# Moving the split of expert weights from GpSimd to ScalarE and VectorE in a mixture-of-experts kernel

**Profile.** The page is one execution under the profiler, slowest core; times in us unless marked ns, Lnnn a source line. Parts: engine busy times, 40 slices in busy tenths (PEclk is TensorE's granted clock), DMA queues, the critical chain, the costliest instruction groups (busy, mean ns, idle before and its releaser), DMA issues. The chain is left out here.

```text
span 1654.3 us, 29411 instructions
## 1 busy us (share of the span) xinstructions
PE 1359.0 (82%) x9230; PEld 1186.0 (72%) x9231; DVE 1110.9 (67%) x2659; ACT 769.8 (47%) x2068; POOL 748.5 (45%) x651
## 2 busy tenths in 40 slices
PE   3869999999999999995777876898983096997866
PEld 3757888888888888883555665788882096997866
DVE  5479999999999999982455425878865043554433
ACT  2336666666666666662454553333322043553423
POOL 2034444444444444442233345445433886237762
PEclk9979999999999999996788897767775598998987
DMA  4113111111111111102000000000002534223422
GB/s 165 28 42 107 55 54 54 54 54 55 60 55 54 54 54 54 54 10 83 1 1 1 1 1 1 1 1 0 0 1 100 169 116 111 38 45 88 111 61 29
DMA packets 55462, 83.76 MB, mean 51 GB/s; under 512 B 13488, under 2 KB 33392, under 8 KB 53360
## 3 DMA queue, kind: packets, MB, share of 16 engines
q1 hardware_dynamic: 36144, 52.27, 10.0%
q0 software_dynamic: 10176, 26.78, 6.5%
q10 hardware_dynamic: 9088, 4.04, 0.9%
HBM read 51.64 MB, written 31.42 MB: 50 GB/s over the span
## 5 line engine op out<-in xcount | busy, mean ns | idle before, releaser
L379 POOL TENSOR_TENSOR a_K<-a_r 128x512 f32<-128x512 f32 x128 | 174.7, 1365 | 239.5 <-DVE a_r L455 239.5
L27 PE MATMUL a_psK<-a_xh,wkh 128*128 128x256 f32 x512 | 158.8, 310 | 1.4 <-DVE a_xl L436 1.4
L29 PE MATMUL a_psK<-a_xh,wkl 128*128 128x256 f32 x512 | 145.9, 285 | 0.0
L28 PE MATMUL a_psK<-a_xl,wkh 128*128 128x256 f32 x512 | 145.6, 284 | 0.0
L27 PE MATMUL e_ps<-e_xh,e_w1h 128*128 128x256 f32 x336 | 102.1, 304 | 52.6 <-DVE e_xl L2031 52.6
L642 PE MATMUL a_psS<-a_K,a_Q 128*128 128x289 f32 x512 | 138.9, 413 | 2.1 <-POOL a_K L379 2.1
L421 DVE SCALAR_TENSOR_TENSOR a_cen<-a_C,a_mv,gb 128x256 f32<-128x256 f32 x128 | 119.4, 975 | 0.0
L27 PEld LDWEIGHTS a_psK<-a_xh,wkh 128*128 128x128 f32 x512 | 98.6, 192 | 22.6 <-issue 15.6
L642 PEld LDWEIGHTS a_psS<-a_K,a_Q 128*128 128x128 f32 x512 | 92.2, 191 | 26.9 <-POOL a_K L379 4.0
L27 PEld LDWEIGHTS e_ps<-e_xh,e_w1h 128*128 128x128 f32 x336 | 69.6, 207 | 54.3 <-DVE e_xl L2031 54.3
L2039 DVE CAST e_dh<-e_ps 128x512 fp32r<-128x512 f32 x84 | 57.6, 686 | 72.6 <-ACT e_ps L2003 72.2
(11 more groups left out here) (298 smaller groups left out, 4340.6 us busy)
## 6 DMA issues: line engine op xcount, KB each, us to landing
token_rows<-fill SPq DMA_DIRECT2D x16, 1032.0 KB, 4.7
a_C<-in_ctx SPq DMA_DIRECT2D x64, 256.0 KB, 2.6
e_w<-in_e_w POOLq DMA_DIRECT2D x16, 1024.0 KB, 5.8
e_xs<-token_rows SPq DMA_DIRECT2D x22, 258.0 KB, 2.8
a_xt<-tail_values SPq DMA_DIRECT2D x64, 33.0 KB
X<-in_x SPq DMA_DIRECT2D x4, 512.0 KB, 8.0
tail_values<-l_ln SPq DMA_DIRECT2D x64, 32.0 KB, 1.6
out<-X SPq DMA_DIRECT2D x1, 2048.0 KB, 23.2
```

Source lines behind the costliest of these rows:

```text
L27: eng.matmul(out, a[0], b[0], start=start, stop=False)
L28: eng.matmul(out, a[0], b[1], start=False, stop=False)
L29: return eng.matmul(out, a[1], b[0], start=False, stop=stop)
L379: pool.tensor_tensor(K[j % 2][:, 2 * G:2 * G + 2, 0:256], r1[G][:, :, :], r2[G][:, :, :], ALU.add).then_inc(s["keys"], 1)
```

**Starting point.**

| | before |
|---|---|
| median of 3 runs | 1652.42 us (1649.65 to 1652.81) |
| profiled execution | 1656.1 us, span 1654.3 us, mean granted clock 0.881 |
| expert stage, first to last matmul of it | about 1327 to 1642 us of the span |
| TensorE busy, 1418 to 1486 us (one expert of eight units) | 68.0 of 68.0 us, 575 matmuls, granted clock 1.00 |
| TensorE busy, 1364 to 1374 us (an expert change) | 0.77 of 10.0 us, granted clock 0.71 |
| TensorE busy, 1374 to 1378 us (right after it) | 3.15 of 4.0 us, 15 matmuls, granted clock 0.50 |
| GpSimd's four issues of weights before its token scatters | 2.44 us, and 0.31 us until the next |

**Reference program.**

```python
def _token_moe(h, gate_W, gate_b, exp_W1, exp_b1, exp_W2, exp_b2):
    flat = h.reshape(-1, D)
    logits = flat @ gate_W + gate_b
    top_v, top_i = jax.lax.top_k(logits, TOP_K)
    w = jax.nn.softmax(top_v, axis=-1)
    w_full = jnp.zeros((N, NUM_EXPERTS), flat.dtype)
    w_full = w_full.at[jnp.arange(N)[:, None], top_i].add(w)
    out = jnp.zeros_like(flat)
    for e in range(NUM_EXPERTS):
        mid = jax.nn.gelu(flat @ exp_W1[e] + exp_b1[e], approximate=False)
        y_e = mid @ exp_W2[e] + exp_b2[e]
        out = out + w_full[:, e:e + 1] * y_e
    return out.reshape(B, T, D)
```

**Change tried.** GpSimd keeps only the scatters. ScalarE makes the high parts of the next expert's weights and VectorE the low parts, once for each expert, inside its first unit. That first unit is written out ahead of the loop, so every expert has at least two units (the unit table counts 2 and one more for each 256 tokens past 512). SyncE issues the weight loads, ahead of the tokens of the expert that it comes to. ScalarE's `turn_out` stands ahead of its wait for `added`.

```diff
@@ -1721,7 +1721,7 @@
 
 
 UT = 256
-UNITS = 2 * B * L // UT + E
+UNITS = 2 * B * L // UT + 3 * E // 2
 REGION = B * L
 ROWW = D + 2
 DUMP = 256
@@ -1741,7 +1741,7 @@
         work, one, two, lg2, sel, slot, prod = (sb(n, [P, GRP, E]) for n in
                                                 ("work", "one", "two", "lg2", "sel", "slot", "prod"))
         run = [sb(f"run{i}", [P, GRP + 1, E]) for i in range(2)]
-        more = sb("more", [P, E, B * L // UT - 1])
+        more = sb("more", [P, E, B * L // UT - 2])
         units = sb("units", [P, E])
         cumf = [sb(f"cumf{i}", [P, E]) for i in range(2)]
         table = sb("table", [P, 2 * E + 2])
@@ -1821,11 +1821,11 @@
                 link(dve.reduce_sum(posf[:, k, :], prod[:, :, :], AXX))
             link(dve.tensor_copy(pos[:, :, :], posf[:, :, :]))
 
-            nk = B * L // UT - 1
+            nk = B * L // UT - 2
             link(dve.tensor_tensor(more[:, :, :], run[0][:, GRP, :].unsqueeze(2).to_broadcast([P, E, nk]),
-                                   steps[:, :].unsqueeze(1).to_broadcast([P, E, nk]), ALU.is_gt))
+                                   steps[:, 1:].unsqueeze(1).to_broadcast([P, E, nk]), ALU.is_gt))
             link(dve.reduce_sum(units[:, :], more[:, :, :], AXX))
-            link(dve.tensor_scalar(cumf[0][:, :], units[:, :], 1.0, None, ALU.add))
+            link(dve.tensor_scalar(cumf[0][:, :], units[:, :], 2.0, None, ALU.add))
             for i in range(3):
                 a, b, d = cumf[i % 2], cumf[(i + 1) % 2], 1 << i
                 dve.tensor_copy(b[:, 0:d], a[:, 0:d])
@@ -1887,6 +1887,9 @@
 
             return entry(eng, e + E + 2, E * REGION // UT - 1)
 
+        def splits_next(e):
+            return not isinstance(e, int) or e < E - 1
+
         def unit_rows(unit):
             return rows[bass.ds(unit * UT, UT), :].rearrange("(j p) d -> p j d", p=P)
 
@@ -1898,15 +1901,31 @@
             for e in (E - 2, E - 1):
                 expert(e, e % 2, entry(eng, e + 1), entry(eng, e + 2))
 
+        raws, highs, lows = (w1, w2), (w1h, w2h), (w1l, w2l)
+
+        def load_weights(eng, i, e, p):
+            eng.dma_start(raws[i][p][:, :, :], io[("e_w1", "e_w2")[i]][e]).then_inc(w_in[i][p], 16)
+
+        def part(a, i, p, c):
+            half = a[i][p].shape[1] // 2
+            return a[i][p][:, c * half:(c + 1) * half, :]
+
         @block.sync
         def _(sy):
             for d, src in ((bs, "e_b"), (ident, "ident")):
                 sy.dma_start(d[tuple(slice(None) for _ in d.shape)], io[src]).then_inc(s["c_in"], 16)
             sy.dma_start(ln2[:, :, :], io["s_cols"][:, 5:7, :]).then_inc(s["c_in"], 16)
+            for e in range(2):
+                for i in range(2):
+                    load_weights(sy, i, e, e)
             sy.dma_start(out[0:REGION, :].rearrange("(g p) d -> p g d", p=P), X[:, :, :]).then_inc(s["kept"], 16)
 
             def expert(e, p, first, end):
                 shift = shift_of(sy, e)
+                if not isinstance(e, int):
+                    for i in range(2):
+                        sy.wait_ge(s[("w1l", "w2l")[i]], 2 * e + 1)
+                        load_weights(sy, i, e + 2, p)
                 with sy.Fori(first, end) as u:
                     sy.wait_ge(s["turned"], u + 1)
                     sy.dma_start(xs[:, :, :], unit_rows(u + shift)).then_inc(s["x_in"], 16)
@@ -1916,17 +1935,9 @@
             sy.wait_ge(s["turned"], entry(sy, E + 1) + 1)
             sy.dma_start(xs[:, :, :], unit_rows(0)).then_inc(s["x_in"], 16)
 
-        raws, highs, lows = (w1, w2), (w1h, w2h), (w1l, w2l)
-
-        def load_weights(eng, i, e, p):
-            eng.dma_start(raws[i][p][:, :, :], io[("e_w1", "e_w2")[i]][e]).then_inc(w_in[i][p], 16)
-
         @block.gpsimd
         def _(pool):
             pool.memset(nought[:, :], 0.0).then_inc(s["nought"], 1)
-            for e in range(2):
-                for i in range(2):
-                    load_weights(pool, i, e, e)
             pool.wait_ge(keep["filled"], FILLS)
             for g in range(GRP):
                 pool.indirect_dma_start(rows, bass.IndirectOffsetOnAxis(pos[:, 0, g:g + 1], 0),
@@ -1945,40 +1956,13 @@
             pool.wait_ge(s["kept"], 16)
             scatter(lambda j: fill[:, j, D:D + 1].bitcast(U32), lambda j: fill[:, j, 0:D])
             pool.tensor_tensor(gap[:, :], nought[:, :], nought[:, :], ALU.add).then_inc(s["gap"], 1)
-            for n in ("w1l", "w2l"):
-                pool.wait_ge(s[n], 1)
-
-            def split(i, e):
-                p, part = e % 2, raws[i][e % 2].shape[1] // 2
-                pool.wait_ge(w_in[i][p], 16 * (e // 2 + 1))
-                for c in range(2):
-                    r = slice(c * part, (c + 1) * part)
-                    shape = [P, part, raws[i][p].shape[2]]
-                    pool.tensor_tensor(highs[i][p][:, r, :], raws[i][p][:, r, :],
-                                       nought[:, :].unsqueeze(2).to_broadcast(shape), ALU.add).then_inc(s[("w1h", "w2h")[i]], 1)
-                for c in range(2):
-                    r = slice(c * part, (c + 1) * part)
-                    pool.wait_ge(s[("w1h", "w2h")[i]], 2 * e + c)
-                    pool.tensor_tensor(lows[i][p][:, r, :], raws[i][p][:, r, :], highs[i][p][:, r, :].bitcast(F32),
-                                       ALU.subtract).then_inc(s[("w1l", "w2l")[i]], 1)
-
-            for e in range(E):
-                first, end = entry(pool, e + 1), entry(pool, e + 2)
-                for i in range(2):
-                    if e < E - 1:
-                        if i == 0 and e >= 1:
-                            pool.wait_ge(s["down"], first + 1)
-                        split(i, e + 1)
-                    if e < E - 2:
-                        pool.wait_ge(s[("w1l", "w2l")[i]], 2 * e + 1)
-                        load_weights(pool, i, e + 2, e % 2)
-                with pool.Fori(first, end) as u:
-                    pool.wait_ge(s["meta_in"], 16 * u + 16)
-                    pool.wait_ge(s["yr"], 2 * u + 2)
-                    pool.wait_ge(s["added"], 32 * u + 32)
-                    pool.wait_ge(s["gap"], u + 1)
-                    pool.tensor_tensor(gap[:, :], nought[:, :], nought[:, :], ALU.add).then_inc(s["gap"], 1)
-                    scatter(lambda j: meta[:, j, 0:1].bitcast(U32), lambda j: yr[:, j, :])
+            with pool.Fori(0, entry(pool, E + 1)) as u:
+                pool.wait_ge(s["meta_in"], 16 * u + 16)
+                pool.wait_ge(s["yr"], 2 * u + 2)
+                pool.wait_ge(s["added"], 32 * u + 32)
+                pool.wait_ge(s["gap"], u + 1)
+                pool.tensor_tensor(gap[:, :], nought[:, :], nought[:, :], ALU.add).then_inc(s["gap"], 1)
+                scatter(lambda j: meta[:, j, 0:1].bitcast(U32), lambda j: yr[:, j, :])
 
         @block.scalar
         def _(act):
@@ -1990,24 +1974,33 @@
                 act.wait_ge(s["xf"], 2 * (u + 1))
                 act.activation(xh[:, :, :], psX[:, :].rearrange("p (k t) -> p k t", k=2), ACT.Copy).then_inc(s["xh"], 1)
 
+            def unit_out(e, p, u, shift, splits):
+                for f in range(FT):
+                    if f % 2 == 0:
+                        act.wait_ge(s["up"], FP * u + f // 2 + 1)
+                    m = ps1[f // 2][:, UT * (f % 2):UT * (f % 2) + UT]
+                    act.activation(m, m, ACT.Gelu, bias=be[p][:, f:f + 1]).then_inc(s["gelu"], 1)
+                turn_out(u + 1)
+                act.wait_ge(s["added"], 32 * u + 32)
+                act.dma_start(meta[:, :, :], unit_rows(u + shift)[:, :, D:ROWW]).then_inc(s["meta_in"], 16)
+                if splits:
+                    for i in range(2):
+                        act.wait_ge(w_in[i][1 - p], 16 * ((e + 1) // 2 + 1) if isinstance(e, int) else 8 * (e + p) + 16)
+                        for c in range(2):
+                            act.activation(part(highs, i, 1 - p, c), part(raws, i, 1 - p, c), ACT.Copy).then_inc(s[("w1h", "w2h")[i]], 1)
+                act.wait_ge(s["meta_in"], 16 * u + 16)
+                act.wait_ge(s["ysum"], u + 2)
+                for j in range(2):
+                    act.activation(yr[:, j, :], ysum[:, j, :], ACT.Copy, scale=meta[:, j, 1:2]).then_inc(s["yr"], 1)
+
             def expert(e, p, first, end):
                 act.activation(be[p][:, :], bs[:, e, :], ACT.Copy).then_inc(s["be"], 1)
                 act.dma_start(b2[p][:, :], io["e_b2"][e]).then_inc(s["b2_in"], 16)
                 shift = shift_of(act, e)
                 act.wait_ge(s["be"], e + 1)
-                with act.Fori(first, end) as u:
-                    for f in range(FT):
-                        if f % 2 == 0:
-                            act.wait_ge(s["up"], FP * u + f // 2 + 1)
-                        m = ps1[f // 2][:, UT * (f % 2):UT * (f % 2) + UT]
-                        act.activation(m, m, ACT.Gelu, bias=be[p][:, f:f + 1]).then_inc(s["gelu"], 1)
-                    act.wait_ge(s["added"], 32 * u + 32)
```

(47 more changed lines are left out.)

**Estimate beforehand.** TensorE was taken to pace the steady run, losing time where experts change. The terms -50 - 9 - 2.7 + 23.8 + 5 + 12 sum to -21 us, so 1631 us was predicted, range 1614 to 1649.

**Outcome.** Run time stayed within half a per cent, down by 0.48%.

The changed kernel took 1644.63 us (median of 8 runs, 1640.04 to 1647.59) against 1651.43 us for the kernel before (8 runs, 1647.95 to 1657.65): 0.9952 of its time, 95% interval 0.9935 to 0.997, a gain of 6.8 us, 5 to 11 by the interval.

What follows compares the result with a forecast made beforehand.

Steps and rivals of the forecast that it cites:

- Six waits for the next tokens: TensorE at expert changes: six waits, 50 us, should go, since the tokens no longer stand behind the scatter.
- Two empty units: First and last experts had one unit each; at least two per expert adds two empty units, 23.8 us.
- The first tokens land 5 us later: Stage start: tokens of the very first unit queue behind two weight halves on SyncE, adding an estimated 5 us.
- GpSimd starts its scatters 2.7 us sooner: GpSimd's four weight issues ahead of its token scatters leave the path, saving 2.7 us.
- Tokens behind the weights at four places: After experts of two units, SyncE awaits the split, issues weights, then tokens: four places, about 3 us each, 12 us.
- Six restarts at a low clock: After TensorE's six waits, about 17 matmuls each at granted clock 0.50, some 1.5 us each; 9 us together go.
- The rival: Weights delay tokens two whole halves, 11.6 us, at start and all six loads: about 1672 us; slower given 0.08.

**Why the prediction had the direction right and the size wrong.**

The change gained 6.8 us by the medians (1651.43 to 1644.63), where 21 us were forecast. In the profiled executions the expert stage, from GpSimd's first instruction of it to the end, took 9.0 us less (385.1 to 376.1); the 2.2 us between the two figures are less than the runs of one kernel spread (1640 to 1648 us) and are not explained further. The main cause of the small gain: the change took about 50 us of waits and 10 us of slow restarts off TensorE and gave most of it back, 28 us by putting each expert's tokens behind weights in SyncE's queue, and 24 us by two added units. The units and 17 of the 28 us had been forecast; the other 11 us are most of the error. With the tokens issued ahead of the weights and nothing else altered, the kernel took 1619.44 us, 0.9789 of before against 0.9952, and its expert stage 348.4 us instead of 376.1.

- **Six waits for the next tokens, 50 us, go: right in size, its reason only in part.** Before, TensorE waited 52.6 us for the low half of the tokens, 2.4 of it at the start; after, only the 2.4 us were left. What removed them was mainly that GpSimd no longer splits weights ahead of its scatter. With the split left on GpSimd and the tokens alone put ahead of the scatter's wait, the kernel gained 11 us: ScalarE then stood before the scatter with the next unit's gelu still to do, and TensorE waited 37.7 us for that. With the split moved and the old order kept, only 5.3 us of the old waits came back, and the kernel took 12 us more than the changed one. The prediction credited the order ("the tokens no longer stand behind the scatter"); the order helps, but by the lesser part.
- **Two empty units cost 23.8 us: right.** The kernel before with only the unit table changed took 1.0156 of its time, 25 us more, and 23.2 us more in the stage.
- **The first tokens land 5 us later, GpSimd starts its scatters 2.7 us sooner: about right.** The first product came 3.0 us later in the stage (57.9 to 60.9 us) against a forecast of 2.3, and 5.7 us sooner again once tokens went ahead of the weights.
- **Tokens behind the weights at four places, where an expert follows one of two units, 3 us each, 12 us: the step that failed.** The four places were the right ones. They cost 21.7 us: from TensorE's first product to its last the changed kernel took 302.9 us, with the tokens ahead of the weights 281.1. 16.1 us of that is idle time, about 4 us at each place, and 5.7 us is low clock. The idle time was priced low: of 3.94 us at the first place, 0.8 us came from the late issue (tokens issued at 1340.4 us, quickest landing 2.7 us, TensorE ready at 1342.3), and 3.1 us from a landing of 5.83 instead of 2.7 us behind the weights. The clock was not priced at all, although the prediction itself counted 1.5 us for each old wait: a new wait of 4.17 us was followed by a granted clock of 0.50 too, 20 matmuls in 4 us where 34 run at 1.00.
- **Six restarts at a low clock, 9 us, go: about right, but four new ones came.** Against 11.83 us a unit, as in the steady run at full clock, TensorE's busy time from its first product to its last held 15.6 us too much before (264.0 for 21 units) and 5.1 us with the tokens ahead of the weights (277.2 for 23). In the changed kernel it was 10.8 us, the 5.7 us of the four places being among them.
- **The terms of the gap.** Forecast -20.9, profiled stage -9.0: 9.7 us more than forecast for the four places (21.7 less 12), 0.7 us for the start, and 2.0 us for what stays with the tokens ahead of the weights (3.9 us of idle time that the forecast left out, chiefly TensorE's waits for VectorE's parts of the gelu, less what it had too little elsewhere); against these, 0.6 us less at the end.
- **The rival**, that tokens would wait for two whole weight halves at the start and at all six loads and turn the gain into a loss, was too dark: the wait came at the start and at four of the five later loads, as the one behind the expert of eight units had time to spare.

The Trainium skill, "DMA: Bandwidth & Descriptors", section "Queues, rings and completion order", says that on each DMA engine the descriptors of a queue are consumed in ring order. The trace agrees: at the first of the four places the tokens were issued at 1340.4 us, right after the second of two halves of weights in SyncE's queue. From then to 1343.8 us the profile shows 166 packets, and none has the 1,032 bytes of a token row; the 256 token rows start from 1343.8 to 1345.6 us, the last of the weights' packets at 1344.1. So 258 KB landed in 5.83 us, where 2.7 us was the quickest.

What stays open: whether the added units can be avoided, by letting an expert of one unit run the written-out first unit and no loop; that was not tried. Nor was a run made with the weight loads on a queue of their own and the split moved, so what the weights cost the tokens there is not shown.

**What to carry to other kernels.**

When loads move to another queue, ask what already stands on it with a deadline, and at what point of the issuing engine's program the new loads' own waits end: here 2 MB that were not needed for two more units went ahead of 258 KB needed within 2 us, and the order of two statements was worth 27 us. Price a new wait of TensorE with the low clock behind it, as one prices the old waits that go. And where an engine is late, reordering its consumers moves the wait to the next thing that the blocked engine has to do; taking the work off the late engine removes it.

**What was not expected of the hardware.**

A wait of TensorE of only 4.17 us was followed by a granted clock of 0.50: in the changed kernel it was 0.76 in the stretch of 1372 to 1376 us, in which the wait lies, 0.50 in the next 4 us, then 0.88. With the order alone changed in the kernel before, a wait of 3.30 us before 1407.0 us was followed by 0.50 too, from 1407 to 1411 us. The changed kernel's two waits of 1.3 us for the gelu's parts left it at 1.00.
